# Score matmuls and score masks of a causal attention by whole tiles of 128 keys instead of four column tiles of 32 keys

### What does this kernel compute?

```python
att = jnp.einsum('bhqd,bhkd->bhqk', q, k) * (1.0 / math.sqrt(HD))
causal = jnp.tril(jnp.ones((Tq, Tq), dtype=bool))
att = jnp.where(causal[None, None], att, jnp.float32(-jnp.inf))
att = jax.nn.softmax(att, axis=-1)
y = jnp.einsum('bhqk,bhkd->bhqd', att, v)
```

### What does the change do?

The step over the lanes, in the score matmuls and in the score mask, becomes the number of keys of the tile (128, or 64 in the last tile) instead of 32, so each of the two inner loops runs once.

```diff
                     tiles = tiles_of(s, j)
+
+                    span = keys
                     for k in range(heads):
                         for t, tile in enumerate(tiles):
                             col = (k * len(tiles) + t) * w
-                            for lane in range(0, keys, 32):
-                                mm = pe.matmul(bank[lane:lane + 32, col + at:col + w], k_terms[c][:, h + k, 128 * tile + lane:128 * tile + lane + 32],
+                            for lane in range(0, keys, span):
+                                mm = pe.matmul(bank[lane:lane + span, col + at:col + w], k_terms[c][:, h + k, 128 * tile + lane:128 * tile + lane + span],
                                                q_terms[:, b, h + k, at:w], start=(k + t == 0), stop=False, skip_group_check=True)
                     if diagonal(s, j):
                         mask = causal_k[:]
                         mask = bass.AP(mask.tensor, mask.offset, [list(mask.ap[0]), [0, heads], [1, keys]])
-                        for lane in range(0, keys, 32):
-                            mm = pe.matmul(scores_at(bank, s, j, heads)[lane:lane + 32, :, 0:keys], ident_b[:, lane:lane + 32], mask,
+                        for lane in range(0, keys, span):
+                            mm = pe.matmul(scores_at(bank, s, j, heads)[lane:lane + span, :, 0:keys], ident_b[:, lane:lane + span], mask,
                                            start=False, stop=True, skip_group_check=True)
                     mm.then_inc(st_ready, 1)
```

### What does the profiler show before the change?

The page is one execution under the profiler, slowest core; times in us unless marked ns, Lnnn a source line. Parts: engine busy times, 40 slices in busy tenths (PEclk is TensorE's granted clock), DMA queues, the critical chain, the costliest instruction groups (busy, mean ns, idle before and its releaser), DMA issues. The chain is left out here.

```text
span 2492.5 us, 73006 instructions
## 1 busy us (share of the span) xinstructions
PE 2243.5 (90%) x31853; PEld 1326.6 (53%) x31853; DVE 1651.6 (66%) x2452; ACT 1213.2 (49%) x2218; POOL 1032.4 (41%) x628
## 2 busy tenths in 40 slices
PE   4998978999899975998996999899976799999999
PEld 2555644555555564555753555555555355555554
DVE  4765777997799345666677998689625755555554
ACT  1120125787677821221123777677832555555554
POOL 1855003777477853658001777567854000000000
PEclk9999998999999985999998999999977899999999
DMA  4001254110100054001235210000045423132230
GB/s 123 2 1 53 67 167 112 41 35 11 32 22 15 8 165 124 1 1 53 67 109 147 61 29 19 24 25 17 10 115 172 123 85 104 57 99 89 68 97 15
DMA packets 158686, 159.79 MB, mean 64 GB/s; under 512 B 47156, under 2 KB 154578, under 8 KB 156850
## 3 DMA queue, kind: packets, MB, share of 16 engines
q1 hardware_dynamic: 147148, 144.83, 19.7%
q10 hardware_dynamic: 11210, 10.20, 1.4%
HBM read 109.14 MB, written 45.65 MB: 62 GB/s over the span
## 5 line engine op out<-in xcount | busy, mean ns | idle before, releaser
L1227 ACT ACTIVATE probs<-banks 128x512 f32<-128x512 f32 (+1 forms) x1300 | 708.3, 580 | 208.1 <-PE banks L1315 138.0
L1181 POOL TENSOR_TENSOR pairs<-probs 128x1024 f32<-128x1024 f32 (+1 forms) x288 | 655.3, 2282 | 296.1 <-ACT probs L1227 214.1
L1239 DVE TENSOR_REDUCE top<-banks 128x3 f32<-128x1536 f32 (+5 forms) x364 | 576.4, 1583 | 147.2 <-PE banks L1291 71.1
L1315 PE MATMUL banks<-q_terms,k_terms 97*32 97x256 f16 (+2 forms) x11552 | 482.0, 263 | 26.2 <-issue 18.1
L1334 PE MATMUL banks<-probs,values 128*32 128x256 f32 (+2 forms) x5792 | 407.2, 360 | 11.6 <-issue 8.3
L1315 PEld LDWEIGHTS banks<-q_terms,k_terms 97*32 97x32 f16 x11552 | 244.1, 97 | 231.6 <-ACT probs L1227 108.7
L413 POOL TENSOR_TENSOR scores<-biased,nmask 112x1008 f32<-112x1008 f32 x112 | 235.5, 2107 | 169.9 <-DVE biased L514 113.9
L1848 PE MATMUL banks<-xs,w_sb 128*128 128x448 f16 x1344 | 274.4, 354 | 7.5 <-DVE xs L1776 5.3
L1870 PE MATMUL banks<-hid,w_sb 128*128 128x448 f16 x1344 | 272.4, 353 | 0.0
L1240 DVE TENSOR_REDUCE top<-banks 128x1 f32<-128x512 f32 (+5 forms) x364 | 226.3, 622 | 0.0
L1788 DVE SCALAR_TENSOR_TENSOR weighed<-gel,up_h,comb_b 128x896 f32<-128x896 f32 x112 | 129.0, 1152 | 142.9 <-ACT gel L1683 142.5
(11 more groups left out here) (191 smaller groups left out, 2551.2 us busy)
## 6 DMA issues: line engine op xcount, KB each, us to landing
comb_b<-comb_rows SPq DMA_DIRECT2D x14, 1792.0 KB
base<-in_x SPq DMA_DIRECT2D x6, 1568.0 KB, 13.2
q_terms<-parts SPq DMA_DIRECT2D x144, 64.0 KB
keys<-in_x SPq DMA_DIRECT2D x4, 1568.0 KB, 8.2
stream_rows<-tiles SPq DMA_DIRECT2D x2, 3136.0 KB, 13.7
parts<-split SPq DMA_DIRECT2D x56, 112.0 KB, 3.0
v_rows<-v_tile SPq DMA_DIRECT2D x56, 112.0 KB, 3.1
tiles_again<-stream_rows SPq DMA_DIRECT2D x14, 448.0 KB, 10.9
```

Source lines behind the costliest of these rows:

```text
L1181: pool.tensor_tensor(pairs[:, n % PAIRS, :, 0:w], probs[:, step % STEPS, :, 0:w], probs[:, (step + 1) % STEPS, :, 0:w], ALU.add).then_inc( ...
L1227: act.activation(probs[0:keys, step % STEPS, h:h + heads, at:w], scores_at(ps[ST[slot[u] % len(ST)]], s, j, heads), ACT.Exp, scale=rate).t ...
L1239: dve.tensor_reduce(top[0:rows, r % 2, 0:HC - 1, kb], banks[0:rows, TRIO:TRIO + HC - 1, 0:w], AX.X, ALU.max).then_inc(max_done, 1)
L1315: mm = pe.matmul(bank[lane:lane + 32, col + at:col + w], k_terms[c][:, h + k, 128 * tile + lane:128 * tile + lane + 32], q_terms[:, b, h + ...
```

### How fast was the old version?

| What | Value |
|---|---|
| time, median of 3 runs | 2497.89 us |
| the profiled execution: time, span | 2494.33 us, 2492.5 us |
| busy over the span: TensorE / its weight loads | 90% / 53% |
| busy: VectorE / ScalarE / GpSimd | 66% / 49% / 41% |
| 740 to 800 us (attention), busy of 60 us: TensorE / VectorE / ScalarE / GpSimd | 59.76 / 54.86 / 48.00 / 45.63 us, granted clock 1.00 |
| line 1315, first and last start by image | 383.1 to 885.5 us, 1335.1 to 1838.3 us |
| line 1315, 256 query columns | 9216 matmuls, 427.2 us busy |
| line 1315, 128 query columns | 768 matmuls, 29.4 us busy |
| line 1315, 64 query columns (last chunk) | 1568 matmuls, 27.7 us busy |
| line 1321 (score mask) | 776 matmuls, 60.0 us busy |
| line 1848 (experts), 448 columns, whole tiles | 1344 matmuls, 274.4 us busy |

### What was expected?

The prediction took TensorE to bound the causal attention. From 2497.9 us it added 134 us for new changes of tile shape and took off 15 us for short matmuls: 2617 us, range 2555 to 2665 us.

### What happened to the run time?

The edit cost 3.9% of the run time.

| What | Before | After |
|---|---|---|
| time, median | 2498.85 us | 2596.61 us |
| ratio | | 1.0389, 95% interval 1.0359 to 1.0419 |
| profiled span | 2492.5 us | 2595.0 us |
| score matmuls, first to last start, image 1 | 502.3 us | 550.8 us |
| the same, image 2 | 503.1 us | 548.3 us |

What follows compares the result with a forecast made beforehand.

Steps and rivals of the forecast that it cites:

- TensorE sets the pace, its groups follow without a pause, and ScalarE has room.: Causal attention, regular stretch: TensorE's groups run without a pause and bound the time; ScalarE and VectorE have room.
- Streaming gains nothing.: Score matmuls: four column tiles already share the array, 0.11 us a head; a whole matmul of 256 columns needs 0.117 us.
- A border costs 0.12 us, and there are three in each of 373 periods: +134 us.: Causal attention: whole-tiled score runs between column-tiled groups add three tile-shape changes, 0.36 us, per 2.70 us period: +134 us.
- Back come 15 us where the matmuls are short.: 64- and 128-column score forms: busy 27.7 and 29.4 us, as whole tiles 23 us; much overlaps masks, so 15 us counted.
- The rival, a border that costs nothing (2483 us).: Causal attention: column-to-whole borders cost nothing, short matmuls give back 15 us, 2483 us; faster by over 0.3% given 0.07.

### Why was the prediction right, and which terms were off?

**The outcome.** Whole tiles for the scores made the kernel 98 us slower, 2596.6 us against 2498.9 (ratio 1.0389, 1.0359 to 1.0419); 2617 us was forecast, 2555 to 2665. Main cause, with "border" for a change of tile shape between neighbouring matmuls: TensorE sets the pace of the attention, its other matmuls there are column-tiled (values, sums, diagonal mask) or row-tiled (maxima), and each score run in a third shape has to be entered and left through a change of shape that lengthens the time by 0.09 to 0.10 us. In the regular stretch the period, from one row-tiled wave of maxima to the next, grew from 2.70 to 2.99 us for three new changes. That the number of changes is what counts was shown by alternating inside the score unit: with only the first head whole, half the whole matmuls but 2296 new changes instead of 1306 outside the last chunk, the kernel took 2696 us, 193 us more than before. That the width of the tiles isn't was shown by two column tiles of 64 keys in place of four of 32: they cost 115 us.

**"TensorE sets the pace, its groups follow without a pause, and ScalarE has room."** Right for the outcome: 93.7 us of the loss lie in the two attentions. But ScalarE had less room than was said. In the kernel before, 375 of the 624 score units of an image outside the last chunk started within 60 ns of ScalarE freeing their bank, and in the regular stretch these waits took 0.08 us of a period; in the changed kernel it was 75 units. The slower TensorE took these waits up, so that a part of each border doesn't show in the time.

**"Streaming gains nothing."** Right. A run of four whole score matmuls takes 0.54 us with one border in it; sixteen column-tiled ones take 0.44 us where they wait for nothing (0.51 where they wait for ScalarE): without the border the same. Four column tiles already ran side by side.

**"A border costs 0.12 us, and there are three in each of 373 periods: +134 us."** Two errors that nearly cancelled, which is luck. There are more borders than I counted: 1376 in both images instead of 1119, since the regular stretch was taken as typical, while there are 862 score runs and not 746 (two in each of 373 periods). And each lengthened the time by 0.093 us, not 0.12: the 1306 outside the last chunk cost 121 us by the span of the score matmuls, and at that price all 1376 cost 128 us, an estimate. The 0.12 us as such holds: three changes of shape take 0.37 us of a period, once the 0.08 us are counted that TensorE no longer waits for ScalarE. What the forecast put at nothing, without a look at that wait, is what the kernel before already lost to it.

**"Back come 15 us where the matmuls are short."** This is the term that was mis-sized most, by more than half: with whole tiles in the last chunk (64 queries) alone the kernel took 2472.2 us, 31 us less than the 2503.3 us of the kernel before beside it (ratio 0.9889, 0.9857 to 0.9921). The score matmuls' span shrank by 27.4 us even with 74 new borders; without them it would be 34 us, an estimate at 0.093 us each. I had counted busy time only. The larger part was idle time: TensorE stood 11.2 us before the 64-column score matmuls and 8.3 us before the value matmuls beside them with nothing that the profile shows to wait for, and both pauses went. The rows were there before the change; the row's second half, idle time and its releaser, had to be read with the first.

**The rival, a border that costs nothing (2483 us).** It didn't occur: the weights of a group in another shape are loaded when its first matmul starts (872.49 us for both) and not ahead, as between groups of one shape (872.73 for 872.94). The Trainium skill, "TensorEngine Tiling (Array Packing)", section "Key Properties", says that a change of the tiling mode, other than of the tile, drains the engine, and the traces agree, with 0.09 to 0.12 us for each.

**What is left.** About 9 us of the 102.5 us between the profiled spans lie outside the score matmuls. Some 4.5 us are in the second image's neighbourhood layer, where the granted clock was 0.96 against 0.99 before, and 2.3 us in a longer wait for the weights of the output projection. Whether the change has a part in these wasn't tried. What the pauses in the last chunk wait for can be read from the DMA packets of the trace before. The profile names a queue for instructions (q8), which brings one packet of 16 KB for each 260 to 277 instructions of TensorE, loads and matmuls. The four last chunks hold 19 pauses of more than 0.3 us, and every one of them ends 1.2 to 1.5 us after such a packet has landed. TensorE starts 68 to 69 instructions in a microsecond there, pauses included, against 47 in the regular stretch. So TensorE most likely runs out of instructions; no run changed the supply alone, but with a quarter of the score instructions the pauses are gone.

### What carries over to other kernels?

Where column-, row- and whole-tiled matmuls alternate in short groups on an engine that sets the pace, count the changes of shape and price each at about 0.1 us (0.11 to 0.12 us where no other wait is taken up by it); a shape that needs fewer instructions pays only if it doesn't add changes, or if the matmuls are so short that instructions are the limit. That limit differs by stage, so choose the form by stage: here whole tiles cost 121 us where a matmul has 128 or 256 columns (the difference of two runs) and gave 31 us where it has 64. Look also for waits that a slower engine takes up: a score unit that starts just behind the release of its bank is one. To find such costs compare the starts of neighbouring groups, since a change of shape hides in the modelled tail of the matmul before it and the engine looks busy.

### What did the runs show of the hardware?

- A change from four column tiles of 32 to two of 64 costs as much as one to a whole tile: 0.10 to 0.11 us at a granted clock of 1.00. Between column tiles of 32 with 97 and with 128 rows in use there is none (0.43 to 0.44 us a group either way).
- At 64 columns, column-tiled score matmuls run into pauses of 0.4 to 2.6 us put down to issue, which end 1.2 to 1.5 us after a 16 KB packet of the instruction queue has landed. With 1568 score matmuls of this form the 64-column score and value groups have 19.5 us of them, with 784 matmuls of twice the width 3.1 us, with 384 whole ones none.
